# Second cross-attention: two chunks' column-tiled value products issued together in every second step

## What was changed

In every odd step the value products of the chunks three and two steps back are issued one behind the other; in even steps none are issued. The scores, units, exponentials and buffers stay as they are.

```diff
@@ -1685,10 +1685,12 @@
                     score(b, u, s)
                     for i in units[first:first + 1]:
                         do(b, 1 - u, i)
-                    if s >= LAG:
-                        weigh(b, u, s - LAG)
-                    elif tail:
-                        weigh(b - 1, 1 - u, NS - LAG + s)
+                    if s % 2:
+                        for back in (LAG + 1, LAG):
+                            if s >= back:
+                                weigh(b, u, s - back)
+                            elif tail:
+                                weigh(b - 1, 1 - u, NS + s - back)
                     for i in units[first + 1:]:
                         do(b, 1 - u, i)
```

## The program it belongs to

```python
q = jnp.einsum('btf,hfd->bhtd', x_to, Wq) + bq[None, :, None, :]
k = jnp.einsum('bsf,hfd->bhsd', x_from, Wk) + bk[None, :, None, :]
v = jnp.einsum('bsf,hfd->bhsd', x_from, Wv) + bv[None, :, None, :]
scores = jnp.einsum('bhtd,bhsd->bhts', q, k) / jnp.sqrt(jnp.float32(DH))
attn = jax.nn.softmax(scores, axis=-1)
out = jnp.einsum('bhts,bhsd->bhtd', attn, v)
concat = jnp.transpose(out, (0, 2, 1, 3)).reshape(out.shape[0], out.shape[2], H * DH)
return concat @ Wo.T + bo
```

## Where the time went without the edit

| what | value |
|---|---|
| median of 3 runs | 2766.74 us |
| the profiled execution's own time | 2767.98 us |
| its span | 2765.9 us |
| busy share PE, VectorE, ScalarE | 92%, 66%, 48% |
| value products (L1671) | 3072 instructions, 210.2 us busy |
| row maxima (L1848) | 624 reductions, 358.4 us busy, 3.8 us idle before them |
| exponentials (L1736) | 768 activations, 344.7 us busy, 270.5 us idle before them, for the scores |
| first and last start of the value products | 1887.4 and 2543.0 us |

### Profiler output for the unedited kernel

The page is one execution under the profiler, slowest core; times in us unless marked ns, Lnnn a source line. Parts: engine busy times, 40 slices in busy tenths (PEclk is TensorE's granted clock), DMA queues, the critical chain, the costliest instruction groups (busy, mean ns, idle before and its releaser), DMA issues. The chain is left out here.

```text
span 2765.9 us, 42264 instructions
## 1 busy us (share of the span) xinstructions
PE 2555.0 (92%) x13388; PEld 1783.9 (64%) x13388; DVE 1833.8 (66%) x3200; ACT 1325.3 (48%) x2152; POOL 977.8 (35%) x579
## 2 busy tenths in 40 slices
PE   8789999999999999999999959869999999998797
PEld 8657777776777777777777748644454454553675
DVE  5767766776677667776777668876766767764212
ACT  0045454544455445544554436414556566565443
POOL 1025455545554555455555622121121121220211
PEclk6589999999999999999999979868999999999798
DMA  3020000000000000000000000023232332330000
GB/s 94 1 89 14 9 22 23 22 1 23 22 23 1 22 23 22 2 22 22 23 11 1 1 0 1 0 76 107 62 86 60 68 86 54 75 75 1 1 0 12
DMA packets 24531, 87.24 MB, mean 32 GB/s; under 512 B 8203, under 2 KB 10696, under 8 KB 23640
## 3 DMA queue, kind: packets, MB, share of 16 engines
q1 hardware_dynamic: 23920, 84.98, 11.8%
q10 hardware_dynamic: 432, 0.07, 0.0%
HBM read 48.61 MB, written 0.82 MB: 18 GB/s over the span
## 5 line engine op out<-in xcount | busy, mean ns | idle before, releaser
L789 POOL TENSOR_TENSOR acc<-acc,p 120x800 f32<-120x800 f32 (+1 forms) x320 | 608.4, 1901 | 576.5 <-ACT p L727 571.0
L641 PE MATMUL pvb<-p,ctxN 120*128 120x400 f32 (+1 forms) x1536 | 582.2, 500 | 6.2 <-issue 5.7
L856 DVE TENSOR_TENSOR p<-ring,krs 120x800 f32<-120x800 f32 (+1 forms) x384 | 379.3, 988 | 219.1 <-PE ring L631 208.9
L706 ACT ACTIVATE sq<-knb 121x512 f32<-121x512 f32 (+1 forms) x372 | 222.4, 598 | 588.8 <-PE knb L564 324.5
L1736 ACT ACTIVATE c_p<-c_ring 120x400 f32<-120x400 f32 (+1 forms) x768 | 344.7, 501 | 270.5 <-PE c_ring L1658 270.5
L727 ACT ACTIVATE p<-p,bias 120x800 f32<-120x800 f32 (+1 forms) x384 | 367.7, 958 | 138.3 <-DVE p L856 137.9
L641 PEld LDWEIGHTS pvb<-p,ctxN 120*128 120x128 f32 (+1 forms) x1536 | 287.6, 189 | 153.5 <-issue 9.9
L1848 DVE TENSOR_REDUCE c_mx<-c_aux 128x1 f32<-128x480 f32 (+3 forms) x624 | 358.4, 647 | 3.8 <-PE c_aux L1640 0.9
L629 PE MATMUL ring<-qp_high,ctx_high 128*120 128x400 f32 (+1 forms) x768 | 346.6, 451 | 4.9 <-DVE p L856 4.9
L1658 PE MATMUL c_ring<-c_qstack,c_kstack 97*120 97x400 f32 (+1 forms) x768 | 251.1, 408 | 23.7 <-ACT c_p L1736 16.1
L631 PE MATMUL ring<-qp_high,ctx_low 128*120 128x400 f32 (+1 forms) x768 | 265.0, 345 | 0.0
(11 more groups left out here) (249 smaller groups left out, 3927.0 us busy)
## 6 DMA issues: line engine op xcount, KB each, us to landing
c_kstack<-c_khigh SPq DMA_DIRECT2D x128, 180.5 KB, 3.8
ctx_in<-in_ctxT SPq DMA_DIRECT2D x16, 722.0 KB, 4.4
c_ctxT<-in_ctxT SPq DMA_DIRECT2D x16, 722.0 KB, 4.1
c_kstack<-c_klow SPq DMA_DIRECT2D x64, 180.5 KB, 3.8
ctxN<-in_ctxN SPq DMA_DIRECT2D x16, 720.0 KB
w_up<-in_w_up SPq DMA_DIRECT2D x2, 2048.0 KB
w_down<-in_w_down SPq DMA_DIRECT2D x1, 2048.0 KB
w_down<-in_w_down SPq DMA_DIRECT2D x1, 1024.0 KB
```

The costliest lines, as they stand in the source:

```text
L641: t = pe.matmul(pvb[:, a, 0:4 * L], ctxN[u][0:rows(c), c, :], p[s % 4][0:rows(c), a * 4 * L:(a + 1) * 4 * L], start=(c == 0), stop=(c == C ...
L789: pool.tensor_tensor(acc[half][0:r, :], acc[half][0:r, :], p[s % 4][0:r, :], ALU.add).then_inc(s_acc, 1)
L856: dve.tensor_tensor(p[s % 4][0:r, :].rearrange("p (a h l) -> p a h l", a=2, h=4), ring[0:r, 2 * (i % 2):2 * (i % 2) + 2, 0:4 * L].rearrang ...
```

## Expected

Bounds in turn: VectorE's maxima (steps 6 to 19), the score and exponential loop (20 to 23), TensorE (0, 1, 4, 5). 2 to 3 us over 15 sequences plus 1.5 us in the last gave 2770.5 us, range 2762 to 2779.

## Measured

The edit cost 0.52% of the run time.

The changed kernel takes 2780.43 us, the median of 20 runs, against 2767.07 us for the kernel before in 20 runs beside them: a ratio of 1.0052, interval 1.0044 to 1.0061, or 13.4 us slower. The runs also spread: from 2771.34 to 2790.88 us, where the kernel before stays within 2765.7 to 2768.97. The profiled execution is the slowest of them, 2790.88 us, span 2788.8 us; it shows what the fastest ones mostly escape: TensorE's granted clock, averaged over the whole program, is 0.941 to 0.945 in the five fastest executions and 0.934 to 0.936 in the five slowest.

A forecast was written before the change was run, and what follows sets the result against it.

The forecast's parts named there:

- a way to 2778 us: Exponential loops: pairs save nothing, take two full sets, lose 0.6 us per loop; about 2778 us; any slower result 0.38.
- The last sequence, which is all loop: Last of 16 sequences: 12 odd steps each 0.1 us longer, about 1.5 us more.
- What TensorE saves where it isn't the limit costs nothing: Steps 6 to 19: VectorE's maxima set the time, TensorE has slack, its savings are not on the path; no size.
- Steps 20 to 23 lose 0.4 us per sequence: Exponential loop: step 21 takes 1.54 us instead of 1.27, step 23 about 1.43; steps without products keep 1.27.
- Steps 0, 1, 4 and 5 gain 0.2 to 0.3 us: Where TensorE is the limit: two pairs per sequence, each saving 0.1 to 0.15 us of TensorE time.
- The stretch of maxima is VectorE's, so it stays as long: Steps 6 to 19: VectorE takes 39 maxima back to back, 22.8 of about 41 us; no change implied.
- the forecast's 0.1 to 0.2 us: Net loss per sequence over 15 sequences, from the loop's loss less the gain in steps 0, 1, 4, 5; 2 to 3 us.
- the 3.5 to 4.5 us of the sum: Whole kernel: 2 to 3 us over 15 sequences plus about 1.5 us in the last; slower, within 0.2%.

## Looking back

### Why the prediction was wrong

The forecast was 2770.5 us, 3.5 to 4.5 us slower and no change that matters; the kernel takes 2780.43 us, 13.4 us more than before. The main cause is TensorE's clock: it falls from 2.4 to 1.2 GHz (granted clock 1.00 to 0.50) where the pairs leave TensorE standing in every second step. With products of no use issued into those waits, and nothing else different, the changed kernel took 2769.77 us, 2.8 us above the kernel before; so some 10.5 of the 13.4 us are the clock. The prediction also named a way to 2778 us, by pairs that save nothing and take two full sets, 0.94 us. That this lies near the measured time is luck: a pair takes 0.82 us.

1. *The last sequence, which is all loop, was to take about 1.5 us longer: 12 odd steps at 0.1 us.* This step failed. The sum priced the loop of scores and exponentials at the full clock throughout. In the profiled execution the last sequence took 50.2 us instead of 31.5, with the clock at 0.50 from 2516.66 us to its end; two steps took 4.12 us there and 2.56 before. With the change in the last sequence alone the kernel took 2776.6 us, 9.2 us more than before. With the change everywhere but in the last one it took 2772.62 us, 5.3 us more. At the full clock the term was about right: with the useless products in the waits and the clock at 1.00 the last sequence took 32.6 us, 1.1 more than before. (12 times 0.1 is 1.2; with the 1.43 us that the prediction gave such a step in place of 1.27 it is 1.9.)

2. *What TensorE saves where it isn't the limit costs nothing.* This was the silent assumption behind point 1. The pairs save TensorE 0.12 us each, but in the loop the exponentials set the pace, so the saving only becomes standing time, and the pairing collects it: 0.65 us in every second step, where it was 0.18 us in each. Filling 0.4 of the 0.65 us in the last sequence alone brought the kernel to 2771.77 us, with that sequence at a clock of 1.00 and the pairs in place. The other way round, the kernel before with shorter value products in its last sequence, no pairs and 0.31 us of standing per step of 1.28 us, lost its clock too and took 2772.66 us, 5.3 us more for less work. The Trainium skill tells in "TensorE: Matmul & The Clock Gate", section "A second HAM failure mode: psum-queue depth-cycling", that short idle spells between groups of products can make the clock swing between its two levels; these traces agree, with waits of 0.31 to 0.65 us. How much of the fall is due to the time saved, and how much to its collection in one wait, no run separates.

3. *Steps 20 to 23 lose 0.4 us per sequence.* About right at the full clock. The odd steps take 1.48 and 1.37 us, against 1.54 and 1.43 forecast, since a pair takes 0.82 us and not 0.88. From step 20 to the next sequence's first score it is 5.42 us instead of 5.11 in the sequence that the forecast was read from, so 0.31. In the later ones it is 5.28 to 5.44 us instead of 4.87 to 4.89 where nothing else disturbs them, so 0.4 to 0.55 (one of them: 1959.16 to 1964.44 us, before 1960.78 to 1965.66). What was missed here is again the clock: in some sequences it falls in or behind those steps for 3 to 7 us (key products of 1.81 us instead of 0.97). With the small losses at full clock this makes the 5.3 us that the kernel lost with the change in the first fifteen sequences alone.

4. *Steps 0, 1, 4 and 5 gain 0.2 to 0.3 us.* The direction held and the size was too small: steps 0 and 1 take 3.40 us instead of 3.69, and from the score of step 4 to the first maxima product it is 4.89 instead of 5.16, 0.56 us in all. The prediction priced a pair in two ways, at 0.88 us in the loop (0.06 saved) and at 0.1 to 0.15 us saved here; it saves 0.12. "TensorEngine Tiling (Array Packing)" in the Trainium skill, section "Key Properties", states that a change of tiling mode drains the array; a pair changes it half as often, and the trace is in line with that: 0.82 us against 2 x 0.47, though no run sets the drain apart from other costs of a set.

5. *The stretch of maxima is VectorE's, so it stays as long.* This was implied, and is wrong by 0.25 us per sequence (22.79 us from the first maxima product to step 20 instead of 22.54). VectorE's last reduction waits 0.34 us instead of 0.14, because its product now stands behind the pair of step 19. This uses up most of the larger gain of point 4. Together 0.45 + 0.25 - 0.56 = 0.1 us per sequence, as forecast, which is the 42.0 to 42.2 us of the undisturbed periods against 41.97. (Over 15 sequences the forecast's 0.1 to 0.2 us are 1.5 to 3 us, not 2 to 3.)

So the 3.5 to 4.5 us of the sum were about right for the chip at a constant clock (2.8 us measured, the useless products' time included), though two of its terms were off in opposite directions, by about 0.3 us each per sequence, and cancelled, and the fastest run, 2771.34 us, lies near the forecast. The clock does not fall at the same place each time (at 2516.66 us in the profiled execution, at 2531.12 us with the change in the last sequence alone), and its mean over an execution goes with the time: 0.945 in the fastest, 0.934 in the slowest. So the spread of 2771 to 2791 us is most likely the clock's; what decides where it falls was not tried.

### What to carry to other kernels

Where another engine sets the pace, time saved on TensorE is not free to give away: look at the granted clock of the stretch, and at what the stretch costs at half of it. Before making TensorE wait longer in a loop that already waits, look for useful work to put into the gap; and a kernel whose runs begin to spread (here 20 us instead of 3) should be looked at in the clock column of its slowest run first. Group work of one tiling mode in the stretches where TensorE is the limit; where it waits, keep the order that held its clock (here one set in each step, with 0.18 us of waiting).

### What the hardware showed that was not expected

- Less work made a kernel slower: 80 of 200 columns left out of the last sequence's value products cost 5.3 us, and in the kernel with the pairs 24 useless products put into that sequence gave 9 us back.
- Once the clock had fallen in the last sequence, it stayed at 0.50 until the sequence's end (2520 to 2560 us), though TensorE was busy 34.55 of 40 us at the lower clock. Between two sequences it came back within some 7 us, behind steps 0 and 1, where TensorE had no wait (around 2090 us: clock 0.50 from 2090 to 2095, 0.82 to 2100, 1.00 behind that).
- At clock 0.50 a pair of value products takes 1.49 us from its start to the next product (2517.61 to 2519.10), against 0.82 us.
